# A four-layer graph network on one core: x3, own rows, duplicate counts and scatter sums moved between stages

**Trace summary.** The page is one execution under the profiler, slowest core; times in us unless marked ns, Lnnn a source line. Parts: engine busy times, 40 slices in busy tenths (PEclk is TensorE's granted clock), DMA queues, the critical chain, the costliest instruction groups (busy, mean ns, idle before and its releaser), DMA issues. The chain is left out here.

```text
span 6562.8 us, 78931 instructions
## 1 busy us (share of the span) xinstructions
PE 3508.5 (53%) x13796; PEld 2196.4 (33%) x13796; DVE 4450.4 (68%) x14431; ACT 1964.9 (30%) x5066; POOL 3001.4 (46%) x3105
## 2 busy tenths in 40 slices
PE   1999977777777785058867232001300345522255
PEld 1556643335433353035545122001200234422243
DVE  5899989993499976368862685278308773443299
ACT  0677751111111111035542014341200232100199
POOL 1661017766633202732237504711372577667654
PEclk9999989995599955578875566556755555555598
DMA  1343321103310045312234017930330343244599
GB/s 39 128 134 133 134 86 27 26 23 124 119 26 26 19 141 212 111 59 68 71 124 148 16 40 163 161 112 27 80 54 0 115 154 112 76 66 60 84 312 276
DMA packets 342274, 637.68 MB, mean 97 GB/s; under 512 B 70883, under 2 KB 102487, under 8 KB 342146
## 3 DMA queue, kind: packets, MB, share of 16 engines
q1 hardware_dynamic: 230786, 482.54, 21.3%
q0 software_dynamic: 111360, 153.83, 13.5%
HBM read 326.96 MB, written 311.89 MB: 97 GB/s over the span
## 5 line engine op out<-in xcount | busy, mean ns | idle before, releaser
L1737 DVE SCALAR_TENSOR_TENSOR work<-psL,w_ring,work 128x128 f32<-128x128 f32 x2352 | 700.4, 340 | 0.0
L1862 POOL DMA_INDIRECT sums_all<-gat_dram,src_slot_i x392 | 383.7, 979 | 582.3 <-PEq L1854 463.4
L1707 ACT ACTIVATE work<-psT 128x128 f32<-128x128 f32 x784 | 214.6, 277 | 1348.2 <-PE psT L1660 1347.8
L1673 PE MATMUL psL<-Wrel,work 128*128 128x512 f32 x784 | 432.7, 634 | 210.2 <-DVE work L1737 195.7
L945 DVE SCALAR_TENSOR_TENSOR work<-carry,in_first,sums_all 128x128 f32<-128x128 f32 x1176 | 433.5, 427 | 69.4 <-PE psT L697 48.1
L805 ACT ACTIVATE work<-psT 128x512 f32<-128x512 f32 x343 | 204.4, 596 | 900.4 <-PE psT L697 900.2
L1645 POOL DMA_INDIRECT work<-in_x,src_i x196 | 187.4, 956 | 501.2 <-SPq L1614 441.7
L1660 PE MATMUL psT<-ident,work 128*128 128x128 f32 x784 | 286.3, 371 | 218.6 <-DMA work<-x_dram,src_i 113.1
L1674 PE MATMUL psL<-Wrel,work 128*128 128x512 f32 x784 | 402.3, 595 | 0.0
L2012 DVE SCALAR_TENSOR_TENSOR sums_all<-sums_all,same_ring (+1 forms) x1176 | 377.2, 381 | 21.5 <-DVE same_ring L2002 11.7
L2024 PE MATMUL psT<-work,link_in 128*128 128x4 f32 x14 | 4.1, 365 | 693.1 <-DVE work L1932 693.1
(11 more groups left out here) (363 smaller groups left out, 10475.5 us busy)
## 6 DMA issues: line engine op xcount, KB each, us to landing
U_dram<-work SPq DMA_DIRECT2D x2, 25872.0 KB
x_dram<-sums_all SPq DMA_DIRECT2D x196, 256.0 KB, 2.0
gat_dram<-RW SPq DMA_DIRECT2D x147, 264.0 KB, 2.1
work<-x_dram SPq DMA_DIRECT2D x147, 256.0 KB, 2.9
sums_all<-U_dram SPq DMA_DIRECT2D x98, 264.0 KB, 5.4
sums_all<-U_dram POOLq DMA_DIRECT2D x98, 264.0 KB, 6.5
sums_all<-in_x SPq DMA_DIRECT2D x98, 256.0 KB, 2.8
z_dram<-sums_all SPq DMA_DIRECT2D x98, 256.0 KB, 2.0
```

What stands on the lines that cost most here:

```text
L1673: A.matmul(out[:, 0:512], g.T2[j % 2], g.Wrel[layer][:, 0:512], start=True, stop=True)
L1737: ins = V.scalar_tensor_tensor(out, p, w, out, ALU.mult, ALU.add)
L1862: nc.gpsimd.indirect_dma_start(g.sums_all[:, (t + 1) * W:(t + 2) * W], None, g.gat_dram, bass.IndirectOffsetOnAxis(g.src_slot_i[:, t:t + 1 ...
```

**Old kernel.**

- time, median of 3 (lowest to highest): 6565.63 us (6562.41 to 6565.83)
- profiled execution: time, span: 6564.43 us, 6562.8 us
- busy: PE, DVE, ACT, POOL: 53%, 68%, 30%, 46% of the span
- mean DMA traffic: 97 GB/s
- instructions: 78,931
- L666 and L1645, L1862 (indirect gathers), mean of one: 0.95 to 0.98 us
- L2081 (scatter-add), mean of one, idle before 196 of them: 1.617 us, 121.4 us (64.1 of it until its own DMA)

**Reference program.**

```python
x = layernorm(x + rgcn(rgcn(x)))     # z = relu(sum_r W_r^T mean_{j in N_r(i)} x[j] + x @ root + b), twice
x = layernorm(x + sage(x))           # mean of x[src] per dst, sigmoid gate, layernorm, relu
h = x
for i in range(3):                   # attention by destination, 4 heads
    xs, xd = h @ Ws[i], h @ Wd[i]
    e = leaky_relu((xs * a_s).sum(-1)[src] + (xd * a_d).sum(-1)[dst], 0.2)
    alpha = segment_softmax(e, dst)
    h = segment_sum(xs[src] * alpha, dst) + b[i]      # relu after the first two
x = layernorm(x + h)
H = x @ W                            # attention by source
s = exp(leaky_relu(H_s[src] + H_t[dst], 0.2) - max)
agg = zeros.at[src].add(s / (denom[src] + 1e-8) * H[dst])
x = layernorm(x + elu(agg + x @ residual_projection))
```

**Patch.** x3 of all nodes is computed in two halves, beside both rows gathers. The own rows are gathered and stored as `xd_dram` by GpSimd and the sync queue in stage `nodes`, where GpSimd also scatters the table of slots; z1 loads them in chunks. The source keys are made and stored in gather `mean` and loaded in gather `first`, where the duplicates are now counted; gather `left` only copies its products. `by_source` has four buffers of sums, not two.

```diff
@@ chunks @@
     loads = {"nodes": [("a", g.X, g.args["x"], "y", 4)],
+             "z1": [("a", g.X, g.xd_dram, "xTp", 4)],
...
-              "z1": [("xd", g.Y, g.xd_dram, "xd", 2), ("z1", g.Z1, part(g.z1_dram), "z1r", 0)],
+              "z1": [("z1", g.Z1, part(g.z1_dram), "z1r", 0)],
...
-        if mode == "z1":
-            @block.gpsimd
-            def _(pool):
...
-                    for j in range(G4):
-                        nc.gpsimd.indirect_dma_start(
-                            g.X[c.h][:, j, :], None, g.args["x"],
-                            bass.IndirectOffsetOnAxis(g.own_ring[c.h][:, j:j + 1], 0)).then_inc(s(f"load_a{c.h}"), 16)
...
-                if mode == "z1":
-
-                    stored(act, "xd", c)
-                    copy(g.Y[c.h][:], g.X[c.h][:], "xd")
-                    yield
@@ nodes @@
                 store("z1", Z1, 4, g.z1_dram[0:N, :], "z1", t.at(7))
+                c = t.at(-1)
+                if c is not None:
+                    h = c.slot(4)
+                    sp.wait_ge(s(f"own{h}"), c.round(4, 32) + 32)
+                    sp.sem_inc(s("turn_sp"), 1)
+                    sp.dma_start(g.xd_dram.rearrange("(p t) f -> p (t f)", t=T)[:, bass.ds(c.times(2 * D), 2 * D)],
+                                 g.nOX[h]).then_inc(s(f"store_xd{h}"), 16)
...
+            def own(t, half):
+
+                c = t.at(0)
+                if c is None:
+                    return
+                h = c.slot(4)
+                at = 4 + 2 * h
+                if half == 0:
+                    if c.since(4):
+                        pool.wait_ge(s(f"own{h}"), c.round(4, 32))
+                        pool.wait_ge(s(f"store_xd{h}"), c.round(4, 16))
+                    POOL.tensor_copy(g.idx_ring[:, at:at + 2], g.own_i[:, bass.ds(c.times(2), 2)]).then_inc(s("own_index"), 1)
+                    after(pool, "own_index", c)
+                pool.sem_inc(s("turn_pool"), 1)
+                POOL.indirect_dma_start(g.nOX[h][:, half * D:(half + 1) * D], None, g.args["x"],
+                                        bass.IndirectOffsetOnAxis(g.idx_ring[:, at + half:at + half + 1], 0)).then_inc(s(f"own{h}"), 16)
+
             def turn(t):
                 scatter(t, 0)
                 scatter(t, 1)
+                own(t, 0)
+                own(t, 1)
@@ all_x3(g, s, block, half) @@
-    n = -(-N // (J * P))
+    both = -(-N // (J * P))
+    n = both // 2 if half else both - both // 2
+    base = (both - both // 2) * J * P if half else 0
@@ gather @@
                 sp.dma_start(g.U_dram[zeroed].rearrange("(p b r) w -> p b (r w)", p=P, b=g.ZB),
                              g.zero_row[:, None, :].to_broadcast([P, g.ZB, g.ZW])).then_inc(s("zeros_stored"), 16)
+                (store_keys if mode == "mean" else load_keys)(sp)
                 sp.wait_ge(s("zeros_stored"), 16)
-
-        if mode == "left":
-            @block.sync
-            def _(sp):
-                keys_by_tile(sp)
...
-                    if mode == "first":
+                    if mode == "left":
                         after(dve, "prod", k, j)
-                        V.tensor_copy(row_of(k, j, 1, W), g.psL[j % 2][:, 0:W]).then_inc(s("read"), 1)
+                        V.tensor_copy(g.a_left[:, bass.ds(k * RING + j, 1), :], g.psL[j % 2][:, None, 0:H]).then_inc(s("read"), 1)
...
+            def first_rows():
                 for t in range(T):
                     dve.wait_ge(s("prod"), t + 1)
-                    V.tensor_copy(g.a_left[:, t:t + 1, :], g.psL[t % 2][:, None, 0:H]).then_inc(s("read"), 1)
+                    V.tensor_copy(g.sums_all[:, (t + 1) * W:(t + 2) * W], g.psL[t % 2][:, 0:W]).then_inc(s("read"), 1)
@@ gather_rows @@
-        if layer == 1:
-            all_x3(g, s, block)
+        all_x3(g, s, block, layer - 1)
@@ by_source @@
-                if k >= 2:
+                if k >= 4:
                     for i in range(2):
-                        act.wait_ge(s(f"added{i}"), 16 * (B // 2) * (k - 1))
-                ACTE.activation(g.RS4[k % 2], g.psL[k % 2][:].rearrange("p (j w) -> p j w", j=B)[:, :, 0:W], ACT.Copy).then_inc(s("sum"), 1)
+                        act.wait_ge(s(f"added{i}"), 16 * (B // 2) * (k - 3))
+                ACTE.activation(g.RS4[k % 4], g.psL[k % 2][:].rearrange("p (j w) -> p j w", j=B)[:, :, 0:W], ACT.Copy).then_inc(s("sum"), 1)
```

More of the change, by code:

```diff
@@ L650, in _ @@
                     rounds(pool, n_chunks, turn)
-        if mode == "z1":
-            @block.gpsimd
-            def _(pool):
[L655 to L664, removed]
-                    for j in range(G4):
-                        nc.gpsimd.indirect_dma_start(
-                            g.X[c.h][:, j, :], None, g.args["x"],
-                            bass.IndirectOffsetOnAxis(g.own_ring[c.h][:, j:j + 1], 0)).then_inc(s(f"load_a{c.h}"), 16)
-                rounds(pool, n_chunks, turn)
         if mode == "x3":
@@ L708, in x_products @@
             def x_products(c):
-                loaded(pe, "a", c, G4 if mode == "z1" else 1)
+                loaded(pe, "a", c)
                 if mode != "z1":
@@ L1236, in turn @@
                 store("z1", Z1, 4, g.z1_dram[0:N, :], "z1", t.at(7))
+                c = t.at(-1)
[5 more added lines that the diff above has]
+                                 g.nOX[h]).then_inc(s(f"store_xd{h}"), 16)
             run(sp, turn)
-            for name, depth in (("z1", 4), ("x1", 8), ("x2", 4)):
+            for name, depth in (("z1", 4), ("x1", 8), ("x2", 4), ("xd", 4)):
                 for h in range(depth):
@@ L1461, in nodes, with all_x3 @@
     ph.end()
-def all_x3(g, s, block):
+def all_x3(g, s, block, half):
     nc = g.nc
@@ L1480, in rows @@
     def rows(table, c):
-        start = N - J * P if c.last else c.times(J * P)
+        start = N - J * P if half and c.last else c.times(J * P, base)
         return table[bass.ds(start, J * P), :].rearrange("(p j) f -> p j f", j=J)
@@ L1495, in turn @@
                 sp.sem_inc(s("turn_sp"), 1)
-                if c.last:
+                if half and c.last:
                     last = Turns(0, n - 2, n - 2, n)
@@ L1592, in gather, with store_keys @@
     half_ring = RING // 2
-    def keys_by_tile(sp):
+    def store_keys(sp):
         key_rows = g.key_dram.rearrange("(t p) -> t p", p=P)
@@ L1600, in keys_by_tile, with load_keys @@
         sp.wait_ge(s("key_stored"), 32)
+    def load_keys(sp):
         for k in range(T // half_ring):
@@ L1679, in product @@
                     ins.then_inc(s("prod"), 1)
[L1681 to L1685, removed]
                 def body(k, first):
@@ L1712, in _ @@
             def _(pe):
+                pe.wait_ge(s("key"), 4)
+                A.transpose(g.psM[0][:, 0, :], g.src_key[:, 0:P], g.ident[:])
+                A.transpose(g.psM[1][:, 0, :], g.src_key[:, T - P:T], g.ident[:]).then_inc(s("keyp"), 1)
                 pe.wait_ge(s("sum"), T)
@@ L1789, in _, with source_keys @@
                 dve.wait_ge(s("zero"), 1)
-            def left_values():
+            def source_keys():
                 V.tensor_copy(g.tmpT[:], g.src_i[:]).then_inc(s("key"), 1)
@@ L1825, in left_values @@
                 V.tensor_scalar(g.tmpT2[:], g.src_key[:], -1.0, g.spare[:, 0:1], ALU.mult, ALU.add).then_inc(s("key"), 1)
-                dve.wait_ge(s("key"), 5)
+                dve.wait_ge(s("key"), 1)
                 dve.wait_ge(s("counted"), T)
                 V.scalar_tensor_tensor(g.tmpT2[:], g.tmpT[:], 0.5, g.tmpT2[:], ALU.is_gt, ALU.mult).then_inc(s("key"), 1)
-                dve.wait_ge(s("key"), 6)
+                dve.wait_ge(s("key"), 2)
                 V.tensor_tensor(g.tmpT2[:], g.tmpT2[:], g.src_key[:], ALU.add).then_inc(s("key"), 1)
-                dve.wait_ge(s("key"), 7)
+                dve.wait_ge(s("key"), 3)
                 V.tensor_copy(g.add_i[:], g.tmpT2[:]).then_inc(s("key"), 1)
-                dve.wait_ge(s("key"), 8)
-            if mode == "left":
-                left_values()
-            else:
+                dve.wait_ge(s("key"), 4)
+            if mode == "first":
+                first_rows()
+            else:
+                if mode == "mean":
+                    source_keys()
                 over(dve, body)
@@ L2080, in _ @@
                 t = first_of(k) + j
-                nc.gpsimd.indirect_dma_start(g.U_dram[i % 2], bass.IndirectOffsetOnAxis(g.add_i[:, t:t + 1], 0), g.RS4[k % 2][:, j, :], None,
+                nc.gpsimd.indirect_dma_start(g.U_dram[i % 2], bass.IndirectOffsetOnAxis(g.add_i[:, t:t + 1], 0), g.RS4[k % 4][:, j, :], None,
                                              compute_op=ALU.add).then_inc(s(f"added{i % 2}"), 16)
@@ L2487, in build @@
         g.ln4 = carve(12)
+        g.nOX = some(4, 2 * D)
         g.bank4 = [t[:] for t in (psM[0], psM[1], psT[0], psT[1])]
@@ L2529, in build @@
         g.acc = [[carve(D) for _ in range(2)] for _ in range(2)]
-        g.zero_row = carve(g.ZW)
         carve = carver(work)
         carve(RING * W + 2 * D)
```

(3 more changed lines are left out.)

**After the run.** Faster: a run takes 0.96% less time than it did.

The changed kernel takes 6500.98 us (median of 4 runs, 6493.54 to 6507.43) against 6564.02 us (6561.39 to 6565.83) before: ratio 0.9904, 95% interval 0.9887 to 0.9921, so 63 us less. The profiled executions have spans of 6498.4 and 6562.8 us, a difference of 64.4.

What follows compares the result with a forecast made beforehand. The prediction priced four stages, each with its own limit: -75 -20 -16 +54 = -57 us gave 6509 us, or 6455 if the keys overtake the zeros. It predicted 6505 us, range 6435 to 6550.

Steps and rivals of the forecast that it cites:

- the gain: First rows gather: ACT normalizes x3 alone for some 87 us after POOL stops; halves fit beside each gather, net -75 us.
- the loss: Second rows gather: sharing the DMA engines with half of x3 may lose 10 us, included in the net -75 us.
- The stall: First attention gather: key loads queue behind the zeros (74 us), so DVE waits at tile 0 and POOL stops: +54 us.
- 24 us of ring: First attention gather: POOL issues about 19 tiles, 24 us, before the full ring stops it.
- the key chain: Gather of left values: without the key chain its 260 us fall by 16 us, the first attention gather taking 244.
- Own rows: Stage z1: without POOL's five instructions a chunk, 5.75 us becomes x1's 5.4 us a chunk, -20 us over 49.
- The nodes: Node stage: POOL goes from 4 to 7.8 us a turn, below the 8.2 us of PE and DVE: 0 us.
- Four groups of sums: Scatter-add stage: POOL waits for its own scatter-adds, not for ACT's copy, so four groups bring 0 us.

**Why the prediction came out right, and which of its steps did not.**

**The main cause.** The kernel became 63 us faster (6564.0 to 6501.0) because x3, computed in halves beside both rows gathers, ends before each gather does. Before, all of x3 stood beside the first one and ran on for 87 us after GpSimd's last gather. The first rows stage fell from 349.3 to 263.8 us and the second grew from 255.9 to 265.4, together -76 us. With x3 whole again beside the first gather and all else as changed, these stages took 349 and 256 us and the kernel 6584.2 us, 0.3% above the kernel before. The smaller gains (z1 -26.7 us, gather left -16.0) do not outweigh the loss in the first attention gather (+59.7).

**x3: the gain right in cause and size, the loss right in size alone.** The forecast was that 25 chunks, at 12 in 100 us, fit beside a gather of about 250 us and that the second stage loses 10 us by sharing the DMA engines: -75 us. Measured: -85.5 and +9.5. In the first rows stage ACT's last x3 instructions began at 4242 us, and the gather's last were issued at 4276. But the 9.5 us are not the DMA engines' doing. GpSimd's idle time in the second gather stayed at 59.4 us, and its instructions took 194.5 us, not 185.3. All 19 of them that took over 1.02 us (up to 2.00) started while DVE added x3's bias (128x1024, 1.22 us). Full DMA engines alone did not lengthen them: in the first attention gather of the kernel before, beside zeros moving at 415 GB/s, none took longer than 1.02 us. That the 10 us came true is luck in the cause. No run left out x3's addition, so this rests on the trace, and on the run told below in which another DVE instruction of this kind was left out.

**The stall: right, and it is the queue's order.** The forecast was that the key loads of the first attention gather, behind the zeros of U1 on the sync queue (26.5 MB; the forecast wrote 25.9), hold DVE at tile 0 and stop GpSimd after 19 tiles. GpSimd did stop after 19 tiles, at 3405.5 us, for 49.25 us. The forecast's own figures, 74 us of zeros less 24 us of ring, give those 50, though it put +54 into its sum. With the zeros issued at the same moment on ACT's queue the DMA engines moved the same 410 GB/s, yet DVE had its keys and the gather spanned 253.2 us, not 303.4. With the zeros in 28 pieces behind the key loads, GpSimd's idle time fell from 108.5 to 59.6 us, that of before. By the Trainium skill, "DMA: Bandwidth & Descriptors", section "Queues, rings and completion order", SP and ACT each own one ring on each of the same 16 DMA engines, descriptors of a ring are consumed in order, and an engine takes turns between rings. The run on ACT's queue agrees: a key load of 448 KB landed in 3.8 us (median) and the zeros in 95.3.

**The step that failed: what the counting costs, and so what gather left gained.** The forecast gave gather left -16 us for the key chain at its head. The 16.0 us came, but the key chain has no part in it. In the kernel before, with the key chain kept and only DVE's comparison of seven tiles' keys (128x896, 1.08 us, 28 times) folded into the counting instruction, that gather went from 260.1 to 244.1 us and the kernel from 6567.8 to 6550.4. An indirect DMA instruction that GpSimd starts early in the comparison takes 1.6 us and more, not 0.94. The cost had been visible before: the instructions of gather left had a mean of 1028 ns, those of the first attention gather 946, and 82 ns times 196 are the 16 us.

**What follows from it.** The cost did not go away: the counting carried it into the first attention gather, where the forecast had nothing for it. The stall was forecast at +54 us and the stage lost 59.7: 48.9 us of idle time, which is less than 54, and 10.7 us of longer instructions. How much they cost depends on where the instructions' starts fall: with the comparison in place it was 18.8 us with the zeros in pieces, and 9.4 with the zeros on ACT's queue. With the zeros on ACT's queue and the comparison gone, the gather spans 244.6 us, as before the change (243.8).

By the Trainium skill, "SBUF — State Buffer", section "Who interferes with whom", a DVE instruction with two SBUF inputs contends with a GpSimd instruction that reads SBUF. The comparison has two such inputs, GpSimd's gather reads its indices from SBUF, and the trace agrees: in the gather of left values before, 25 of the 28 comparisons had a gather instruction start 0.22 us or more after their own start, and each of these 25 ended 0.81 to 0.83 us after its comparison; the other three met one that had started 0.07 to 0.09 us earlier, which took its usual 0.94 us. The same section infers that such a DVE instruction leaves the descriptor generation of a DMA issued by GpSimd alone; here the gather took 16 us longer, and the measurement decides. The short DVE instructions of the counting (128x128, 0.28 us) also have two SBUF inputs; with them alone the mean of a gather instruction stayed at 947 ns.

**Own rows: right, a little short.** The forecast was that GpSimd's five instructions a chunk pace z1 at 5.75 us and that TensorE then runs it at x1's 5.4 us: -20 us. These two paces give 17 us over 49 chunks, not 20. From first to last transposition z1 took 281.1 us before and 259.9 after, 21.2 less (5.86 and 5.41 us a chunk). Another 4.7 us came at the head, where TensorE now waits 4.01 us for a direct load, not 8.68 us for the first gathered rows. With ACT's copy of the rows put back into z1, the kernel took 6508.7 us and the pace stayed (593 PE instructions in 200 us against 592). The nodes cost nothing: the next stage starts at 957.7 us after and at 957.6 before, though GpSimd now issues until 944 us and not 515.

**Four groups of sums: right.** The scatter-adds went from 425.0 to 423.1 us from first to last issue. They wait for their own DMAs (55 us after, 64 before), not for the sums.

**The sum.** -75 -20 -16 +54 gave 6509 us and the text settled on 6505; 6501.0 was measured. The close match owes something to chance: z1 gained 7 us more than its term, the first attention gather lost 6 us more than its own, the 16 and 10 us had other causes than the forecast's, and three stages in no term changed by -4.0, -5.4 and +7.0 us. The first of these distances, from gather mean to gather first, was 836.9 us before, 832.9 after, and 832.7 in the kernel before with only the comparison gone, which does not touch it.

**Left open.** The -5.4 and +7.0 us belong to the two stretches from an attention's start to the next rows gather, which no edit touches. Over the eight profiled executions of all kernels here, the first took 328.6 to 338.9 us and the second 326.3 to 338.9, and the kernel before with the comparison gone had 338.9 and 333.7, against 334.0 and 326.3. So neither figure need be the change's. The mean granted clock of TensorE over the chunk windows went from 0.91 to 0.96 of full speed in the first and from 0.97 to 0.93 in the second, and was 0.86 in the execution with 338.9 us, so they go with the clock; what sets the moment of its rise was not tried.

**What to carry to other kernels.**

A transfer that something waits for has to stand ahead of a long one on the same queue, or on another queue: count the bytes in front of it before moving a load. When work moves between stages, compare the mean of one instruction on the engine that paces each stage, not only the stages' lengths: 1028 against 946 ns named the counting's real cost, and that it would move along with it. Side work that outlasts its host stage is worth splitting over all hosts of the same kind, up to the point where it ends with them.

**What the runs showed of the hardware beyond the expected.**

The sync queue's own instruction was held too. Behind the zeros, the longest issue of a key load took 47.5 us, against 319 ns for the median. Single line of the kernel after:

```profile
L1612 SPq DMA_DIRECT2D work<-key_dram x28: 319/319/47457, 3383.5 to 3646.0; - x28
```

The same held in gather `mean`, where the store of the keys stands behind the zeros of U0: its issue took 48.3 us. With the zeros on ACT's queue no issue of a key load took longer than 2.0 us. So here the queue behind one large store blocked the engine that issues as well, not only the transfer. GpSimd's indirect DMAs were issued at their full pace, 1.25 us apart, beside the same zeros until the ring was full.

Sharing the DMA engines made the gathers land later, and did not slow their issue. In the second rows gather beside half of x3, with the DMA engines busy 0.90 of the time, an indirect DMA took 12.3 us to land (median), against 3.1 us before, when nothing ran beside it. The 196 issues took 253.1 us, not 243.8, and those 9.2 us are the instructions that DVE's additions lengthened.
